# GpSimd gathers ahead of the scatter of four experts ago, the last experts in two other banks, first loads as one piece per partition

**Profiler page.** How to read it: one execution, slowest core, us unless ns; L and a number is a source line. 1 busy time by engine, 2 the same in 40 slices (tenths; PEclk the granted TensorE clock), 3 DMA queues, 4 the chain that set the end, 5 groups by cost and what they waited for, 6 DMA issues and landing times.

```text
span 280.6 us, 7306 instructions
## 1 busy us (share of the span) xinstructions
PE 234.4 (84%) x3077; PEld 188.5 (67%) x3077; DVE 143.2 (51%) x359; ACT 96.9 (35%) x239; POOL 135.3 (48%) x148
## 2 busy tenths in 40 slices
PE   0499966398679998898899998999899999798950
PEld 0498966143344444887888897898788788787840
DVE  1698999999844888574454334323122121122210
ACT  2889842653365333001232222323133222133110
POOL 4321431558961345227416755366545675533641
PEclk9999995759999999799999999999999999999995
DMA  7999966000111000023467788676877677864411
GB/s 219 297 323 342 319 243 266 8 1 0 50 54 36 0 0 0 2 61 104 157 197 221 206 267 281 194 193 206 277 258 213 203 224 254 282 204 96 97 19 16
DMA packets 17554, 44.83 MB, mean 160 GB/s; under 512 B 3018, under 2 KB 11332, under 8 KB 15476
## 3 DMA queue, kind: packets, MB, share of 16 engines
q1 hardware_dynamic: 12468, 40.08, 41.6%
q0 software_dynamic: 4352, 3.64, 9.2%
q10 hardware_dynamic: 704, 0.67, 0.9%
HBM read 40.67 MB, written 3.71 MB: 158 GB/s over the span
## 4 chain that ended last, share of the span: by engine, by line
PE 38%; DMA 20%; DVE 15%; POOL 11%; issue 8%; ACT 4%; SPq 1%; POOLq 1%; DVEq 0%; ACTq 0%
DMA co<-x3d,idm 10%; PE bank L1256 7%; DMA ring<-in_xtok 6%; PE fw L1222 6%; POOL out L506 5%; PE fw L1211 3%; PE fw L1213 3%; DMA out<-co,idn 3%; PE fw L1101 2%; PE fw L1099 2%; PE bank L1193 2%; DVE RA L899 2%; PE fw L1100 2%; POOL co L497 2%; PE bank L1265 2%
## 5 line engine op out<-in xcount | busy, mean ns | idle before, releaser
L506 POOL DMA_INDIRECT out<-co,idn x32 | 48.5, 1515 | 54.3 <-DVE co L944 39.4
L936 DVE TENSOR_TENSOR conv<-conv,fw 128x444 f32<-128x444 f32 x32 | 19.8, 618 | 67.1 <-ACT conv L645 65.3
L497 POOL DMA_INDIRECT co<-x3d,idm x32 | 34.8, 1087 | 23.1 <-DVE scs L919 10.4
L645 ACT ACTIVATE conv<-fw 128x444 f32<-128x444 f32 x32 | 17.3, 541 | 69.0 <-PE fw L1224 65.0
L1211 PE MATMUL fw<-conv,ring 128*128 128x148 f32 x180 | 38.7, 296 | 1.3 <-DVE conv L936 0.8
L1213 PE MATMUL fw<-conv,ring 128*128 128x148 f32 x180 | 37.3, 289 | 0.0
L1256 PE MATMUL bank<-ring,conv 128*32 128x192 f32 x768 | 34.8, 328 | 1.5 <-issue 1.5
L409 POOL TENSOR_TENSOR rs<-ve,half 112x4 f32<-112x4 f32 (+3 forms) x14 | 15.8, 1132 | 31.4 <-DVE ve L721 17.3
L1211 PEld LDWEIGHTS fw<-conv,ring 128*128 128x128 f32 x180 | 28.2, 190 | 2.4 <-ACT conv L640 1.5
L1256 PEld LDWEIGHTS bank<-ring,conv 128*32 128x32 f32 x768 | 23.8, 110 | 6.9 <-issue 1.8
L1213 PEld LDWEIGHTS fw<-conv,ring 128*128 128x128 f32 x180 | 28.4, 190 | 0.0
(11 more groups left out here) (193 smaller groups left out, 428.9 us busy)
## 6 DMA issues: line engine op xcount, KB each, us to landing
ring<-in_Wexp SPq DMA_DIRECT2D x16, 1152.0 KB, 6.4
ring<-in_Wexp SPq DMA_DIRECT2D x16, 576.0 KB, 5.1
RA<-in_xT SPq DMA_DIRECT2D x2, 1344.0 KB, 16.0
ring<-in_xtok SPq DMA_DIRECT2D x2, 672.0 KB, 8.8
ring<-in_xtok SPq DMA_DIRECT2D x1, 1344.0 KB, 18.1
RA<-in_xT SPq DMA_DIRECT2D x1, 1008.0 KB, 19.9
wsh<-in_Wsh SPq DMA_DIRECT2D x1, 864.0 KB, 16.0
x3d<-u SPq DMA_DIRECT2D x5, 168.0 KB, 2.1
```

What stands on the lines that cost most here:

```text
L497: g_.indirect_dma_start(out=xg[0:n, e % 2, hf, :], out_offset=None, in_=x3d, in_offset=row_list(idm[0:n, e, hf:hf + 1])).then_inc(gath[e % ...
L506: g_.indirect_dma_start(out=out_rows, out_offset=row_list(idn[0:n, e, hf:hf + 1]), in_=ob[0:n, e % 2, hf, :], in_offset=None, compute_op=A ...
L645: a_(sg[:, hf, :], bank[2 * hf][:, 0:3 * CAP], ACT.Silu).then_inc(s["silu_done"], 1)
L936: v.tensor_tensor(hT[:, k, 3 * hf:3 * hf + 3, :].rearrange("p f c -> p (f c)"), sg[:, hf, :], bank[2 * hf + 1][:, 0:3 * CAP], ALU.mult).th ...
```

**Starting point.**

| | before |
|---|---|
| time, median of 3 runs | 284.45 us (284.28 to 284.68) |
| profiled execution, its own time | 282.69 us |
| its span | 280.6 us |
| mean granted TensorE clock | 0.952 |
| busy: TensorE / VectorE / ScalarE / GpSimd | 84% / 51% / 35% / 48% |
| all DMA engines, 7 to 28 us: GB/s in slices of 7 us | 297, 323, 343 |
| first and last down product (L1256) | 143.1 us, ends near 270.5 us |
| scatter calls on GpSimd (L506) | 32, 48.5 us busy |
| gather calls on GpSimd (L497) | 32, 34.8 us busy |

**Computes.**

```python
def tok(x):                       # 32 images, 36 patches of 768 values, plus a class token
    h = layernorm(p, ln1_w, ln1_b)
    h = layernorm(einsum('bsp,pd->bsd', h, W) + b, ln2_w, ln2_b)
    return concatenate([cls, h], 1) + pos          # (32, 37, 192)

def attn(u):                      # kernel K from A, B, C, delta, then an FFT convolution
    return ifft(fft(u) * fft(K))[:L].real

def ffn(hidden_states):           # n = 1184 tokens, d = 192, 16 experts, capacity 148
    scores = sigmoid(x @ gate_weight.T)
    topk_score, topk_ids = top_k(scores.T, capacity)
    xg = x[topk_ids]
    out = einsum(silu(xg @ Wg) * (xg @ Wu), Wd) * topk_score[..., None]
    y = zeros((n, d)).at[topk_ids.reshape(-1)].add(out.reshape(-1, d))
    return y + shared_expert(hidden_states)

h = tok(x)
h = h + attn(layernorm(h))
h = h + ffn(layernorm(h))
```

**Patch.** Three things are changed. On GpSimd the scatter that follows the gather of expert e is that of expert e - 4 where it was e - 3. The down product of expert 14 goes to banks 6 and 4 where it went to 5 and 7, and no longer waits for the outputs of expert 13; the others stay in 5 and 7. And the host lays out `xtok`, `xT` and `W` so that each of their loads reads one contiguous piece of memory per partition; bytes and order of the loads stay.

```diff
@@ -189,7 +189,7 @@
         dft = sb("dft", [TP, F_LEN])
         ident = cst[:, C_ID:C_ID + P]
         RA = sb("RA", [P, E * NT * CAP // 2])
-        xT_sb = RA[:, 0:KC * M].rearrange("p (c m) -> p c m", c=KC)
+        xT_sb = [RA[:, KC * TP * a:KC * TP * b].rearrange("p (c m) -> p c m", c=KC) for a, b in GROUPS]
         Eb = RA[:, KC * M:KC * M + 13 * D].rearrange("p (s d) -> p s d", s=13)
         onehot = RA[:, :].bitcast(BF16).rearrange("p (e t c k) -> p e t c k", e=E // 2, t=NT, k=2)
         ring = sb("ring", [P, 2, WLEN])
...
@@ -309,7 +309,6 @@
         Zb = lambda t: bank[t // 2][0:TP, (t % 2) * D:(t % 2 + 1) * D]
         K7_BANK = [6, 7, 3]
         Jb = bank[6][:, 0:1]
-        rest_ps = bank[7][:, 0:QD]
 
         @block.sync
         def _(sp):
...
@@ -318,15 +317,15 @@
             def load_xk(i):
                 a, b = XK[i]
                 dst = ring_t[0:TP, a:b, :] if b <= RT else conv_t[0:TP, a - RT:b - RT, :]
-                sp.dma_start(dst, xtok[a:b, :, :].rearrange("t p c -> p t c")).then_inc(ld_xk[i], 16)
+                sp.dma_start(dst, xtok[:, a:b, :]).then_inc(ld_xk[i], 16)
 
             def load_xT(g):
-                c = slice(GROUPS[g][0] * TP, GROUPS[g][1] * TP)
-                sp.dma_start(xT_sb[:, :, c], xT[:, :, c]).then_inc(ld_xT[g], 16)
+                c = slice(KC * TP * GROUPS[g][0], KC * TP * GROUPS[g][1])
+                sp.dma_start(RA[:, c], xT[:, c]).then_inc(ld_xT[g], 16)
 
             load_xk(0)
             sp.dma_start(vec[:, :, :], lnw).then_inc(ld_w, 16)
-            sp.dma_start(Wr[:, :, :], W.rearrange("(c p) d -> p c d", p=P)).then_inc(ld_w, 16)
+            sp.dma_start(Wr[:, :, :], W).then_inc(ld_w, 16)
             load_xk(1)
             load_xT(0)
             load_xk(2)
...
@@ -511,15 +510,15 @@
             pool.wait_ge(s["idx_done"], 1)
             gather(0)
             gather(1)
-            for e in range(2, E + 3):
+            for e in range(2, E + 4):
                 if e < E:
                     pool.wait_ge(s["idx_done"], list_of(e) + 1)
                     pool.wait_ge(s["xg_T"], e - 1)
                     gather(e)
-                if e == 3:
+                if e == 4:
                     pool.wait_ge(s["base_st"], 16 * 6)
-                if e >= 3:
-                    scatter(e - 3)
+                if e >= 4:
+                    scatter(e - 4)
 
         @block.scalar
         def _(act):
...
@@ -651,12 +650,12 @@
             silu(0, 1)
             gathered(1, 1)
 
-            def copy_rest(e, k, last=0):
+            def copy_rest(e, k, last=0, b=7):
 
 
                 act.wait_ge(s["o_done"], e + 1 + last)
                 for i in range(4):
-                    ins = a_(rest[:, k, i * QD:(i + 1) * QD], rest_ps[i * QG:i * QG + RC, :], ACT.Copy)
+                    ins = a_(rest[:, k, i * QD:(i + 1) * QD], bank[b][i * QG:i * QG + RC, 0:QD], ACT.Copy)
                 ins.then_inc(s["rest_done"], 1)
 
             def step(e, k, last=False, group=None):
...
@@ -677,7 +676,7 @@
             with act.Fori(3, E // 2 - 1) as i:
                 step(i * 2 + 1, 1)
                 step(i * 2 + 2, 0)
-            copy_rest(E - 2, 0)
+            copy_rest(E - 2, 0, b=4)
             silu(E - 1, 0)
             silu(E - 1, 1)
             copy_rest(E - 1, 1, last=1)
...
@@ -936,9 +935,9 @@
                 v.tensor_tensor(hT[:, k, 3 * hf:3 * hf + 3, :].rearrange("p f c -> p (f c)"), sg[:, hf, :],
                                 bank[2 * hf + 1][:, 0:3 * CAP], ALU.mult).then_inc(s["h_done"], 1)
 
-            def outputs(e, k):
+            def outputs(e, k, b=5):
                 dve.wait_ge(s["o_done"], e + 1)
-                v.tensor_tensor(ob[:, k, 0, :], bank[5][:, 0:D],
+                v.tensor_tensor(ob[:, k, 0, :], bank[b][:, 0:D],
                                 scs[:, bass.ds(e, 1), 0].to_broadcast([P, D]), ALU.mult).then_inc(s["ob_done"], 1)
                 dve.wait_ge(s["rest_done"], e + 1)
                 v.tensor_tensor(ob[0:RC, k, 1, :], rest[:, k, :],
...
@@ -968,7 +967,7 @@
                 step(i * 2 + 1, 1, scat=i * 64 - 32)
                 step(i * 2 + 2, 0, scat=i * 64)
             dve.wait_ge(s["scat"], 32 * (E - 3))
-            outputs(E - 2, 0)
+            outputs(E - 2, 0, b=6)
             hidden(E - 1, 1, 0)
             hidden(E - 1, 1, 1)
             dve.wait_ge(s["scat"], 32 * (E - 2))
...
@@ -991,7 +990,7 @@
                     for c in range(KC):
                         if t == 0:
                             pe.wait_ge(s["wc"], c + 1)
-                        mm = t_.matmul(Zb(t), xT_sb[:, c, t * TP:(t + 1) * TP], Wc[:, c, :],
+                        mm = t_.matmul(Zb(t), xT_sb[g][:, c, (t - a) * TP:(t - a + 1) * TP], Wc[:, c, :],
                                        start=(c == 0), stop=(c == KC - 1))
                     mm.then_inc(s["z_done"], 1)
 
...
@@ -1248,21 +1247,21 @@
                                    skip_group_check=True)
                 mm.then_inc(s["gu_done"], 1)
 
-            def down_rows(k, a, b):
+            def down_rows(k, a, b, o=5):
 
                 for f in range(a, b):
                     for g in range(P // MG):
                         c = slice(g * MG, (g + 1) * MG)
-                        mm = t_.matmul(bank[5][c, 0:D], hT[:, k, f, c], ring[:, k, WD + f * D:WD + (f + 1) * D],
+                        mm = t_.matmul(bank[o][c, 0:D], hT[:, k, f, c], ring[:, k, WD + f * D:WD + (f + 1) * D],
                                        start=(f == 0), stop=(f == FT - 1), skip_group_check=True)
                 return mm
 
-            def down_rest(k, a, b):
+            def down_rest(k, a, b, r=7):
 
                 for f in range(a, b):
                     for g in range(4):
                         o = WD + f * D + g * QD
-                        mm = t_.matmul(rest_ps[g * QG:g * QG + RC, :], hT[:, k, f, P:CAP],
+                        mm = t_.matmul(bank[r][g * QG:g * QG + RC, 0:QD], hT[:, k, f, P:CAP],
                                        ring[:, k, o:o + QD], start=(f == 0), stop=(f == FT - 1),
                                        skip_group_check=True)
                 return mm
...
@@ -1307,9 +1306,10 @@
 
 
             pe.wait_ge(s["h_done"], 2 * E - 2)
-            pe.wait_ge(s["ob_done"], 2 * E - 4)
-            down(0, E - 2, 16 * (E // 2))
             pe.wait_ge(s["xgT_done"], E)
+            pe.wait_ge(ld_wd[0], 16 * (E // 2))
+            down_rows(0, 0, FT, o=6)
+            down_rest(0, 0, FT, r=4).then_inc(s["o_done"], 1)
             pe.wait_ge(ld_gu[1], 16 * (E // 2))
             gate_up_half(1, 0)
             gate_up_half(1, 1)
...
@@ -1360,9 +1360,10 @@
     zero = np.zeros((1, D), np.float32)
     pos = g["tok_pos"]
     data = {
-        "xT": xtok.reshape(M, KC, P).transpose(2, 1, 0),
-        "xtok": xtok,
-        "W": g["tok_W"],
+        "xT": np.concatenate([xtok[p:q].reshape((q - p) * TP, KC, P).transpose(2, 1, 0).reshape(P, -1)
+                              for p, q in GROUPS], 1),
+        "xtok": xtok.transpose(1, 0, 2),
+        "W": g["tok_W"].reshape(KC, P, D).transpose(1, 0, 2),
         "lnw": np.stack([g["tok_ln1_w"].reshape(KC, P).T, g["tok_ln1_b"].reshape(KC, P).T], 1),
         "tokc": np.stack([row(g["tok_cls"].reshape(1, D), g["tok_ln2_b"][None]), row(pos[0:1], pos[1:]),
                           row(zero, g["tok_ln2_w"][None]), np.broadcast_to(g["tok_b"][None], (TP, D))], 1),
```

**Estimate beforehand.** TensorE was taken to set the pace in the expert stage, stopped mainly by the transpose of late gathered rows. Sum: 284.45 - 5.5 (gather) - 2 (loads), with 0 for the banks, = 276.9 us, range 274.0 to 280.0.

**After the run.** Run time went down by 3.6%.

| | before | after |
|---|---|---|
| time, median of 4 executions | 284.37 us (282.66 to 284.68) | 278.51 us (274.00 to 282.52) |
| ratio to before | | 0.9641, 95% interval 0.9578 to 0.9704 |
| profiled execution, its own time / span | 282.69 / 280.6 us | 282.38 / 280.3 us |
| mean granted TensorE clock in it | 0.952 | 0.931 |
| busy: TensorE / VectorE / ScalarE / GpSimd | 84 / 51 / 35 / 48% | 84 / 51 / 35 / 49% |

The ratio makes it 10.2 us faster (0.0359 x 284.37), 274.2 us; the two medians are 5.9 us apart. The ratio leaves out slower executions that show a lower mean clock, and two of these four are such, the profiled one among them (282.4 and 282.5 us), so its trace has to be read stage by stage.

A forecast was written before the change was run, and what follows sets the result against it.

The forecast's parts named there:

- The gather goes out at least 3 us sooner: Expert stage: gather issued ahead of the wait for outputs and both scatter calls; 5.5 of 6.2 us of stops go.
- The two banks save 1.5 us of TensorE: Down product of expert 14: two further banks let it start without waiting for expert 13's outputs, 1.5 us of TensorE.
- I count 0: End of the kernel: scatters each wait for the one before to land, so the banks' 1.5 us counts as 0.
- The loads in larger pieces carry 2 us through: Start: VectorE's last wait for token loads and part of the second go; about 2 us carry through.
- My 1 to 4 us for the landing: Start: larger pieces should land the token loads that VectorE waits for 1 to 4 us sooner.
- A slower end through contention: Expert stage: earlier gather runs against weight loads and scatter, about half a microsecond late per step, 288 us; slower: 0.05.

**Why the prediction was right, and where a term was off.**

The kernel became 10.1 to 10.2 us faster, to about 274.2 us by the ratio; 276.9 us had been forecast, in a range from 274.0 to 280.0, so the time lies just inside its lower end. The main cause is the one that was named. Before, GpSimd issued each gather behind a scatter that had to wait for an expert's outputs, so the rows came late and TensorE's weight loads stood idle seven times for 6.2 us in all. With the order of gather and scatter changed alone, the kernel took 278.0 us against 284.1, TensorE did not wait for a gather any more, and the stretch from the first to the fourteenth down product fell from 112.7 to 106.7 us. With the whole change but one gather, that of expert 6, back behind the scatter that it had passed, one stop of 1.20 us came back, at that expert, where it had been 1.26 us before.

- *The gather goes out at least 3 us sooner, more than the longest stop of 1.7 us, and 5.5 of the 6.2 us are gained.* The mechanism and the gain are right: 6.0 us in the trace, 6.1 us by time (interval 4.3 to 8.0). The lead was 2.0 to 6.8 us and for two experts below the 3 us. With the reorder alone and each gather held until the outputs were ready, 1.2 to 2.9 us ahead of its place before, nothing was lost (278.1 us).
- *The two banks save 1.5 us of TensorE, and "I count 0", as the end goes by the scatters.* This step failed. The change of the banks alone brought 3.0 us by time (interval 0.5 to 5.5) and 1.4 us in its trace. I had read the profile's last wait, for the landing of the scatter before, as what set the end. But before, that landing ended at 271.15 us and the 128 rows of the last outputs were ready at 270.91 us, and the last scatter was issued at 271.68 us: 0.77 us behind the outputs, as it is after outputs elsewhere (0.76 to 0.87 us), and not the 0.27 us that it is after a landing. So by these times the end went over TensorE and the outputs. With the other banks TensorE's last product came 1.6 us sooner, the outputs were ready at 269.29 us, and now the landing at 270.2 us released the last scatter, at 270.44 us; that is where the gain stops at 1.2 us for this scatter. How the 1.4 us of the trace and the 3.0 us of the times go together isn't settled; the interval holds both. Nor do traces show what the banks bring beside the reorder: with the reorder the last scatter waits for a landing, and from the copy of the first expert's rows to the last scatter it is 120.8 us with the reorder alone, 121.0 and 123.2 us in the two traces of the whole change. Only the times have it, 278.0 us with the reorder alone against 274.2 with the whole change.
- *The loads in larger pieces carry 2 us through.* The mechanism was right and the size was off: 0.9 us by time, with zero inside the interval, and 0.9 us in the mean of four traces against four (VectorE begins on the third load at 21.8 and 22.7 us). From 7 to 14 us the DMA engines moved 301 to 332 GB/s with the new layouts and 272 to 297 with the old (four traces each). My 1 to 4 us for the landing was a guess from the best slices. The Trainium skill, "DMA: Bandwidth & Descriptors", Specifications, puts the smallest transfer for line rate at 512 B; the pieces before were 768 to 3,072 B, so by that rule the layouts would bring nothing. The rates of the eight traces lie apart and speak against that; the time of the layouts alone (ratio 0.997, 0.9916 to 1.0024) does not separate a small gain from none.
- *A slower end through contention, the gather against weights and scatters.* Not seen: no trace with the reorder has TensorE waiting for a weight load from memory in the expert stage. What did grow is GpSimd's wait for scatters to land, 5.3 to some 30 us, and in the two traced executions of the whole change the last scatter was issued 3.8 and 5.8 us after the last outputs were being copied, against 0.95 us before. Most of that lag comes from the gather of expert 6, which waits 6.4 us for its list of indices with a ready scatter behind it: with that scatter put ahead, the lag was 1.2 us. It gave no shorter time (275.7 us, ratio 0.977 against 0.964 for the whole change), so this lag, which the prediction did not have, isn't shown to be a cost in the shorter executions.

So the sum came near in part by luck, as errors of opposite sign met: 1.1 us too much for the loads, 1.4 to 3.0 us too little for the banks, and 0.6 us too little for the reorder. With 3.0 us for the banks they make up 2.5 of the 2.7 us that the forecast was off; with 1.4 us a rest of 1.8 us stays open.

**What to carry to other kernels.**

A queue that runs in program order holds back whatever stands behind a wait: put the operation whose inputs are ready early (a gather) ahead of the one that must wait (a scatter); here a lead of 2.1 to 2.9 us was enough where the stops were up to 1.7 us. Where the last step waits for two things, look up when each was ready before you count a saving on one as zero, as the profile names only one of them and can name the wrong one. And compare an effect under a microsecond over several traces: one pair of traces said "no gain" here and another "0.9 us".

**What the runs showed of the hardware that was not expected.**

- In both traced executions of the whole change the first gather took 5.6 and 5.7 us from the issue of its second half to landing; in the six other traces it had landed after at most 3.7 us, with the same stores to `out` in flight beside it. In these two TensorE then stood idle for 2.3 us, and its granted clock was 0.71 and 0.61 in the first (in the other 0.70 and 0.96) in the two windows of 5 us from 130 us on. With the layouts alone the same windows had the full clock (the value 1.00 behind the five engines):

```profile
130.00:135.00 5.00, 4.94 (x49) 4.64 (x49) 0.01 (x1) 0.55 (x2) 1.87 (x2) 1.00 0.17 42
135.00:140.00 5.00, 4.21 (x34) 3.81 (x34) 2.99 (x3) 0.96 (x2) 3.27 (x2) 1.00 0.73 252
```

  These two executions took 282.4 and 281.5 us. Of the eleven executions of the whole change on record five took 277.3 to 282.5 us and six 272.8 to 275.1; whether the late first gather is behind the other three long ones isn't shown. Whether the change makes it more frequent stays open: none of the six other traces has it, but each is one execution.
- A scatter's landing took 7.28, 5.91, 5.75, 6.06 and 5.12 us in one chain of after, against 4.09 us for the second last scatter of the kernel before. With about 2 us from one call to the next that is as long as TensorE's step of 8.0 us from expert to expert, so a scatter that has fallen behind catches up slowly.
